# Two of four attention heads scored through TensorE in the 512-feature edge pass

## The diff under test

For the 512-feature pass `by_pe` becomes 2. DVE still takes the maximum of all four heads, but multiplies and sums only heads 0 and 1 (128x512 each), into a buffer `product` of its own. Heads 2 and 3 go through PE: four 128x128 transposes into PSUM (`flip`), an ACT copy of 128x512 to SBUF (`flatten`), four products with one column each (`attend`), and a small DVE copy (`take`) two rows after the maximum. The ring `larger` goes from six buffers to two, the layout of `turned` is head-major, ACT flattens row r - 1 ahead of the negation in its row r, and PE takes `attend`, `flip` and `add_slots` in this order.

```diff
-        larger = ph.sb("larger", [P, MR, K, F])
-        turned = ph.sb("turned", [P, 2, K, max(by_pe, 1), P])
+        larger = ph.sb("larger", [P, 2, K, F])
+        product = ph.sb("product", [P, K, HD * f])
+        turned = ph.sb("turned", [P, 2, max(by_pe, 1), K, P])
...
                 for r in range(R + 5):
+                    if by_pe and 1 <= r <= R:
+                        flatten(r - 1)
                     if r + 2 < R:
                         negate(r + 2)
-                    if by_pe and r < R:
-                        flatten(r)
...
                 for r in range(R + 6):
+                    if by_pe and 1 <= r <= R:
+                        attend(r - 1)
+                    if by_pe and r < R:
+                        flip(r)
                     if r >= 6:
                         add_slots(r - 6)
-                    if by_pe and r < R:
-                        flip(r)
-                    if by_pe and 1 <= r <= R:
-                        attend(r - 1)
...
                 def compare(r):
+                    mine = product[:]
                     v.wait_ge(t_ready, r + 1)
-                    if by_pe and r >= MR:
-                        v.wait_ge(flipped, r - MR + 1)
-                    v.tensor_tensor(larger[:, r % MR].rearrange("p k (h f) -> p k h f", h=H),
+                    if by_pe and r >= 2:
+                        v.wait_ge(flipped, r - 1)
+                    v.tensor_tensor(larger[:, r % 2].rearrange("p k (h f) -> p k h f", h=H),
...
-                    mine = larger[:, r % MR, :, 0:HD * f]
-                    v.tensor_tensor(mine, mine, wide(att_row[:, 0:HD * f], 1, K), ALU.mult)
+                    v.tensor_tensor(mine, larger[:, r % 2, :, 0:HD * f], wide(att_row[:, 0:HD * f], 1, K), ALU.mult)
...
-                    if by_pe and 1 <= r <= R:
-                        take(r - 1)
+                    if by_pe and 2 <= r <= R + 1:
+                        take(r - 2)
...
-                                    for k in range(2)], att=(att1, cols1, 0))
+                                    for k in range(2)], att=(att1, cols1, 2))
```

More of the change, by code:

```diff
@@ L811, in joint_rows @@
     HD, HP = H - by_pe, H // NP_
-    CH, RING, MR, WR, SR = 3, 12, 6, 6, 4
+    CH, RING, WR, SR = 3, 12, 6, 4
     chunks = [(s, min(CH, R - s)) for s in range(0, R, CH)]
@@ L865, in flatten @@
                         act.wait_ge(attended, r - 1)
-                    act.activation(turned[:, r % 2].rearrange("p k h e -> p (k h e)"), psum_m[:, 0:K * by_pe * P],
+                    act.activation(turned[:, r % 2].rearrange("p h k e -> p (h k e)"), psum_m[:, 0:K * by_pe * P],
                                    ACT.Copy).then_inc(flat_ready, 1)
@@ L904, in flip @@
                         pe.wait_ge(flat_ready, r)
[L905 to L908, removed]
+                    for h in range(by_pe):
+                        at, of = h * K * P, (HD + h) * f
+                        for k in range(K):
+                            last = pe.transpose(psum_m[:, at + k * P:at + (k + 1) * P], larger[:, r % 2, k, of:of + f],
                                                 C.ident[:])
@@ L918, in attend @@
                             at = k * by_pe + h
-                            last = pe.matmul(psum_e[:, at:at + 1], turned[:, r % 2, k, h, :],
+                            last = pe.matmul(psum_e[:, at:at + 1], turned[:, r % 2, h, k, :],
                                              att_cols[:, HD + h:HD + h + 1], start=True, stop=True)
```

## The computation

```python
xl = (x @ Wl).reshape(n, heads, ch)          # heads = 4, ch = 128
xr = (x @ Wr).reshape(n, heads, ch)
g = xl[src] + xr[dst]
e = jnp.einsum('ehc,hc->eh', jax.nn.leaky_relu(g, 0.2), att)
p = jnp.exp(e - segment_max(e, dst)[dst])
out = segment_sum(p[:, :, None] * xl[src], dst) / segment_sum(p, dst)
```

## Where the time went without the edit

| what | value |
|---|---|
| time, median of 3 runs | 10035.18 us (10021.96 to 10039.56) |
| the profiled execution | 10036.3 us, its span 10034.5 us |
| this pass: first negation of a target to the last maximum | from 6811.5 us to about 8126 us of the span |
| 7200 to 7500 us of the span: DVE, ACT, PE, PE weight loads, POOL busy | 267.91, 153.00, 154.74, 106.43, 150.67 us |
| the same stretch: granted TensorE clock, share of DMA | 0.73, 0.62 |
| 9800 to 9900 us (last feed-forward layer): PE busy, granted clock | 100.00 us, 1.00 |
| two neighbouring bursts of eight PE matmuls at L930 in the timeline | 3.78 us, 1.98 us |

### Profiler output for the unedited kernel

How to read it: one execution, slowest core, us unless ns; L and a number is a source line. 1 busy time by engine, 2 the same in 40 slices (tenths; PEclk the granted TensorE clock), 3 DMA queues, 4 the chain that set the end, 5 groups by cost and what they waited for, 6 DMA issues and landing times. The chain is left out here.

```text
span 10034.5 us, 99416 instructions
## 1 busy us (share of the span) xinstructions
PE 5473.5 (55%) x20113; PEld 4056.9 (40%) x20113; DVE 5555.2 (55%) x14651; ACT 2989.6 (30%) x8992; POOL 4984.9 (50%) x5076
## 2 busy tenths in 40 slices
PE   1333664745527766766763234774555546555496
PEld 1332433634426434444432233773333334223385
DVE  8664664558763112122127444468888875777432
ACT  1002871110013332333320046324555522333121
POOL 0775762157501774774764757105444433777301
PEclk9998776867758667667665555897777767555698
DMA  1322652545401553554541111016666643554254
GB/s 60 51 48 64 160 153 91 176 117 158 124 16 44 157 158 116 158 151 122 158 144 40 35 12 13 21 45 182 177 176 176 178 120 114 136 135 131 91 180 148
DMA packets 754668, 1137.96 MB, mean 113 GB/s; under 512 B 179239, under 2 KB 569050, under 8 KB 753850
## 3 DMA queue, kind: packets, MB, share of 16 engines
q0 software_dynamic: 245568, 612.79, 23.2%
q1 hardware_dynamic: 508666, 520.67, 16.3%
HBM read 798.04 MB, written 334.92 MB: 113 GB/s over the span
## 5 line engine op out<-in xcount | busy, mean ns | idle before, releaser
L930 PE MATMUL psum_s<-weighed,ident 128*128 128x258 f32 (+1 forms) x2652 | 1122.2, 585 | 1115.7 <-DVE state L1005 626.2
L598 POOL DMA_INDIRECT G<-l_mixed,src_main x1326 | 1255.9, 947 | 844.5 <-POOLq L68 441.3
L621 PE MATMUL psum<-weighed,ident 128*128 128x256 f32 x2652 | 1175.3, 590 | 530.1 <-ACT weighed L610 527.4
L930 PEld LDWEIGHTS psum_s<-weighed,ident 128*128 128x128 f32 x2652 | 716.5, 288 | 1521.0 <-ACT weighed L882 1374.1
L716 PE MATMUL psum<-weighed,ident 128*128 128x260 f32 (+2 forms) x2380 | 854.2, 517 | 767.4 <-DVE state L781 343.9
L621 PEld LDWEIGHTS psum<-weighed,ident 128*128 128x128 f32 x2652 | 672.6, 280 | 1031.5 <-ACT weighed L610 937.9
L634 DVE SCALAR_TENSOR_TENSOR state<-state,cont_main,psum 128x256 f32<-128x256 f32 x660 | 317.2, 481 | 1334.9 <-PE psum L621 1334.9
L716 PEld LDWEIGHTS psum<-weighed,ident 128*128 128x128 f32 x2380 | 610.5, 291 | 1010.7 <-issue 389.7
L847 POOL DMA_INDIRECT G<-l_left,src_main x884 | 883.3, 999 | 269.4 <-issue 269.4
L684 POOL DMA_INDIRECT G<-l_source,src_main x884 | 839.2, 949 | 281.8 <-issue 238.6
L610 ACT ACTIVATE weighed<-G,weight_main 128x256 f32<-128x256 f32 x1326 | 601.0, 500 | 1103.5 <-DMA G<-l_mixed,src_main 1103.5
(11 more groups left out here) (413 smaller groups left out, 10689.4 us busy)
## 6 DMA issues: line engine op xcount, KB each, us to landing
run<-state SPq DMA_DIRECT2D x663, 128.0 KB, 1.9
run<-state SPq DMA_DIRECT2D x442, 129.0 KB, 3.2
w1s<-in_L_ffn_w SPq DMA_DIRECT2D x32, 1024.0 KB
w2s<-in_L_ffn_w SPq DMA_DIRECT2D x32, 1024.0 KB, 6.1
run<-state SPq DMA_DIRECT2D x221, 132.0 KB, 2.0
run<-state SPq DMA_DIRECT2D x221, 130.0 KB, 3.3
run<-state SPq DMA_DIRECT2D x221, 128.5 KB, 2.1
rows_i<-in_dst_rows SPq DMA_DIRECT2D x56, 448.0 KB, 4.7
```

The costliest lines, as they stand in the source:

```text
L598: pool.indirect_dma_start(out=G[:, r % RING, k, :], out_offset=None, in_=e.source, in_offset=bass.IndirectOffsetOnAxis(ap=g.src[:, r * K + ...
L621: last = pe.matmul(psum[:, r % WR, 0:F], C.ident[:], weighed[:, r % WR, k, :], start=(k == 0), stop=(k == K - 1))
L930: last = pe.matmul(psum_s[:, r % 2, part, 0:w], C.ident[:], weighed[:, r % WR, k, part * w:(part + 1) * w], start=(k == 0), stop=(k == K - 1))
```

## Expected

DVE bounds the pass and would save 1.06 us a row less 0.2 for the copy, but PE decides how much arrives: about 5.3 us a row, 221 x 0.67 = 150 us less, 9885 us, range 9832 to 9990 us.

## On the chip

Faster: a run takes 0.63% less time than it did.

| | before | after |
|---|---|---|
| time, median | 10037.37 us (10021.96 to 10041.47, 4 runs) | 9973.16 us (9969.08 to 9978.90, 4 runs) |
| ratio | | 0.9937, 95% interval 0.9923 to 0.9951 |
| span of the profiled execution | 10034.5 us | 9977.2 us |
| rows of the pass done from 7200 to 7500 us | 50 | 53 |

The kernel became 64 us faster. That is clear of the noise. The forecast was 152 us; the measured time lies inside the stated range of 9832 to 9990 us, in its slower half, near the end.

What follows compares the result with a forecast made beforehand.

Steps and rivals of the forecast that it cites:

- DVE bound the pass before: The pass before the change: DVE busy 267.9 of 300 us, its state update waiting for PE only 0.9 us in 50 rows.
- half of a 1225 ns product and half of a 1220 ns sum: DVE's row: at 694 ns for each 128x512 operation, the row loses 2 x 0.53 = 1.06 us.
- The copy out of PSUM: DVE's row: the small copy puts about 0.2 us back, leaving a row of about 5.1 us.
- the case that DVE alone sets the pace: Whole pass: 221 rows give 221 x 0.87 = 190 us, which ends at 9845 us.
- the one from PE's load to the pace: PE's row: 6.0 us at clock 0.73, nearer 4.1 at high level, against DVE's 5.1; expected about 5.3 us a row.
- some rows at the low level in which the loop waits for PE: PE's rows: denser and mostly at the high clock level, some at the low one; about 5.3 us a row.
- The prices of PE's work: PE's row at clock 0.73: present work 3.1 us, transposes 1.2 us, one-column products 1.7 us, together 6.0 us.
- a transpose leaves two records: PE's transposes: four leave eight records of about 0.15 us, 1.2 us a row.
- The way in which it was to end slower: `attend` waits for the previous row's copy, clock stays or falls, PE needs 6.3 us a row: 66 us more, 10100 us; slower 0.11.

## Looking back

### Why the direction was right and the size was not

DVE bound the pass before, as the prediction said: it was busy 268 of 300 us and waited for PE for 0.9 us. That half of a 1225 ns product and half of a 1220 ns sum are worth 1.06 us a row was right as well. After the change the two took 692 and 685 ns, and a kernel that only drops that half from DVE, with nothing done in its place, took 9802 us (one run), 1.06 us a row less than before. The copy out of PSUM took 0.15 us, where 0.2 was reckoned. So DVE's own saving is about 0.91 us a row, some 200 us: with almost no wait for PE the kernel took 9831 and 9833 us in two different forms, where the prediction had 9845 us for the case that DVE alone sets the pace.

The main cause of the measured outcome, 64 us and not about 200, is a wait of DVE for PE's sums, once in three rows. In the changed kernel a group of three rows takes 17.01 us (from one maximum behind the score, 7300.22 us, to the next, 7317.23 us); DVE stands still in it for 2.14 us, of which 0.19 is there without any wait for PE. 1.95 us in 221/3 groups are 144 us. Over the whole pass DVE waited 155.9 us for the sums, and 10.0 us before the change; 146 us off the saving of about 200 leave 55, near the 64 us measured. The two kernels that removed the wait spent 7.1 and 9.1 us in it and were 140 and 142 us faster than the changed one. The wait has two parents, and the removal of either ends nearly all of it:

- Order. PE's row begins with the one-column products, which wait for DVE's copy of the row before, and DVE reaches that copy only after the score and a whole maximum, product and sum. The sums that DVE needs a row later stand behind it; the change itself had moved them from the first to the last place in PE's loop. With the sums put ahead of the products, and nothing else changed, the kernel took 9831 us. With the products in other PSUM columns, so that they needn't wait for that copy, it took 9852 us.
- Clock. While PE waits it is idle for 3.67 us, and it comes out at 1.2 GHz: products, transposes and sums take 1.83, 1.09 and 3.43 us, and 1.02, 0.63 and 1.91 us at 2.4 GHz. From the copy on DVE leaves PE 4.06 us; the slow row needs 6.2, the fast one 3.4. With seven useless products put into that idle stretch, and the order as it was, the clock was granted at 1.00 instead of 0.80 and the kernel took 9833 us.

The step of the prediction that failed is the one from PE's load to the pace. It set PE's mean work of a row, 6.0 us at the mean clock or 4.1 us at the high level, against DVE's mean row of 5.1 us, and guessed 5.3 us between them. Measured, the mean work of PE is 4.5 us a row at a clock of 0.80, below DVE's row, and PE itself waited 85 us in 300: by the comparison of means it shouldn't have cost anything. The row took 5.67 us because in one row of three a start that depends on DVE and a deadline that DVE sets lie only 4.06 us apart. The prediction allowed for some rows at the low level in which the loop waits for PE, but worked out neither which rows nor how long; its 5.3 us were a value between two means, and that the range took the result in is no sign that the mechanism was seen. This could have been read before the run. The wait of `attend` for `take`, and the place of `take` behind the score in DVE's order, are in the diff. The trace of before shows 2.7 us of score from one state update to the next maximum, and of each group of three rows it shows the level behind the longest wait: from 7200 to 7500 us PE's sums were made 16 times behind a wait for DVE of 4.2 us or more, and took 3.39 to 3.78 us each time, never 1.98.

The prices of PE's work were also too high, and the statement that a transpose leaves two records was wrong: in the changed kernel four transposes leave four records. They took 0.79 us a row (41.9 us in 53 rows) and not 1.2, the one-column products 1.27 us (67.5 us) and not 1.7, and the sums, at a clock of 0.80 and not 0.73, 2.4 us (128.0 us) and not 3.1. That error went the other way, towards a slower forecast.

The way in which it was to end slower, PE-bound at 6.3 us a row, named the right edge, the wait of `attend` for the copy, but drew the wrong thing from it: in the row behind that wait PE is full (busy for 6.00 of 6.10 us), but over 300 us it is idle for 85, and with 3 us more of work in three rows the kernel got faster by 140 us.

### What to carry to other kernels

When work moves to an engine with slack in the mean, lay out one full period of the loop, the rare step (here a score in every third row) included, and for each result on the path set the moment at which its producer may start against the moment at which it is wanted. In an engine's order of calls, put what another engine waits for ahead of what waits for that engine; three reordered calls were worth 142 us here. Price TensorE's step behind a long wait at the level that the trace shows behind such waits, not at the mean clock: in the changed kernel it was 1.2 GHz behind each of 18 waits of 3.67 to 4.03 us, with a mean of 0.80.

### What was not expected of the hardware

More work made PE and the kernel faster: with 3.2 us of useless products in each idle stretch the granted clock rose from 0.80 to 1.00 over 300 us, the mean of one matmul of the sums fell from 457 to 381 ns, and the remaining gaps, the longest of 1.0 us, did not lower it.

A product of f32 on DVE took 692 ns at 128x512 and 1225 ns at 128x1024, so half of the elements saved 0.53 us and not half of 1.22. The Trainium skill, page "VectorE: DVE Perf Modes", section "The TRN2 errata — SBUF-src ops pay a fixed extra latency per instruction", gives (N+151)/0.96 ns for an f32 `tensor_tensor` add. Applied to the product, as an estimate, that is 691 and 1224 ns, and the two traces agree with it.
